# Cross-attention: nine adjacent tiles pooled, normalization on GpSimd, output bias in the residual

**Profile.** How to read it: one execution, slowest core, us unless ns; L and a number is a source line. 1 busy time by engine, 2 the same in 40 slices (tenths; PEclk the granted TensorE clock), 3 DMA queues, 4 the chain that set the end, 5 groups by cost and what they waited for, 6 DMA issues and landing times. The chain is left out here.

```text
span 7099.7 us, 121205 instructions
## 1 busy us (share of the span) xinstructions
PE 5495.5 (77%) x41473; PEld 3328.8 (47%) x41473; DVE 4255.4 (60%) x8682; ACT 2687.9 (38%) x3382; POOL 1605.1 (23%) x1474
## 2 busy tenths in 40 slices
PE   4777599999999996317777738999999999999631
PEld 3555354455544544215555425555555555555411
DVE  4555576667666763544444446666666666666348
ACT  1222154545544552212222224444544545445310
POOL 1000000000000002212222213444544444445100
PEclk8777698989988996657777768999999999999865
DMA  1111212121212100314434203333333333333000
GB/s 34 29 31 27 61 32 59 30 59 41 48 31 58 49 9 3 74 40 105 98 89 107 44 14 98 94 88 88 94 92 88 91 90 93 91 89 79 7 0 12
DMA packets 330711, 420.51 MB, mean 59 GB/s; under 512 B 95432, under 2 KB 213072, under 8 KB 328144
## 3 DMA queue, kind: packets, MB, share of 16 engines
q1 hardware_dynamic: 328912, 407.29, 24.0%
q10 hardware_dynamic: 1280, 6.56, 0.4%
HBM read 160.55 MB, written 95.70 MB: 36 GB/s over the span
## 5 line engine op out<-in xcount | busy, mean ns | idle before, releaser
L2645 DVE TENSOR_REDUCE c_maxima<-c_psA 128x1 f32<-128x512 f32 (+1 forms) x3328 | 2081.3, 665 | 946.7 <-PE c_psA L2434 909.7
L2302 ACT ACTIVATE YT<-c_psS 128x1024 f32<-128x1024 f32 (+1 forms) x1664 | 1703.2, 1024 | 1499.6 <-PE c_psS L2460 800.0
L2434 PE MATMUL c_psA<-c_KS,c_QS 96*128 96x512 f32 (+1 forms) x4096 | 1244.5, 391 | 128.5 <-DVE c_KP L2622 62.2
L2222 POOL TENSOR_TENSOR c_sums<-c_sums,YT 128x1024 f32<-128x1024 f32 x384 | 909.2, 2368 | 664.5 <-ACT YT L2302 652.0
L2434 PEld LDWEIGHTS c_psA<-c_KS,c_QS 96*128 96x128 f32 x4096 | 715.4, 199 | 360.0 <-DVE c_KP L2622 102.6
L2477 PE MATMUL c_psO<-YT,XO 128*32 128x256 f32 (+1 forms) x9984 | 805.3, 395 | 0.7 <-ACT YT L2302 0.5
L2460 PE MATMUL c_psS<-c_QS,c_KS 98*128 98x512 f32 (+1 forms) x1664 | 643.3, 469 | 33.1 <-issue 32.5
L2464 PE MATMUL c_psS<-c_QS,c_KS 98*128 98x256 f32 (+1 forms) x3328 | 627.6, 311 | 21.7 <-issue 21.7
L2464 PEld LDWEIGHTS c_psS<-c_QS,c_KS 98*128 98x128 f32 (+1 forms) x3328 | 451.4, 187 | 277.8 <-issue 194.6
L2460 PEld LDWEIGHTS c_psS<-c_QS,c_KS 98*128 98x128 f32 (+1 forms) x1664 | 258.1, 195 | 364.8 <-issue 262.0
L2477 PEld LDWEIGHTS c_psO<-YT,XO 128*32 128x32 f32 (+1 forms) x9984 | 231.4, 109 | 338.3 <-issue 267.4
(11 more groups left out here) (301 smaller groups left out, 7213.3 us busy)
## 6 DMA issues: line engine op xcount, KB each, us to landing
c_KS<-c_KP SPq DMA_DIRECT2D x1536, 64.0 KB, 2.0
c_KS<-c_KP SPq DMA_DIRECT2D x768, 72.1 KB, 2.1
c_KS<-c_k_parts SPq DMA_DIRECT2D x48, 800.5 KB, 10.7
c_k_parts<-c_KP SPq DMA_DIRECT2D x16, 1601.0 KB, 5.7
a_KS<-a_k_parts SPq DMA_DIRECT2D x48, 512.0 KB, 7.1
a_QS<-a_q_parts SPq DMA_DIRECT2D x48, 512.0 KB, 13.5
c_QS<-c_q_parts SPq DMA_DIRECT2D x192, 128.0 KB, 2.6
c_q_parts<-c_QP SPq DMA_DIRECT2D x80, 256.0 KB, 2.0
```

The source lines that it names most:

```text
L2222: nc.gpsimd.tensor_tensor(sums[:, :, :], before, E[:, (k * KT + q) % ER, :, :], ALU.add).then_inc(added, 1)
L2302: nc.scalar.activation(E[0:n, (k * KT + kt) % ER, :, :], psS[0:n, (k * KT + kt) % SR, :, :], ACT.Exp, scale=scale).then_inc(exped, 1)
L2434: ins = mm(psA[:, slot, j * n:j * n + n], QS[0:MAX_AT, slot_q, g if small else 0, hh, qt * P:qt * P + P], KS[0:MAX_AT, slot_k, g if small ...
L2645: nc.vector.tensor_reduce(maxima[:, qt, heads[0]:heads[0] + len(heads), c], src, AX.X, ALU.max).then_inc(free[job[0]], 1)
```

**Timings so far.**

| what | value |
|---|---|
| time, median of 3 runs | 7102.06 us (7087.21 to 7117.91) |
| the profiled execution's own time | 7101.4 us |
| its span in the profile | 7099.7 us |
| mean granted TensorE clock, share of full speed | 0.847 |
| TensorE busy, whole span | 5495.5 us (77%) |
| VectorE busy, whole span | 4255.4 us (60%) |
| ScalarE busy, whole span | 2687.9 us (38%) |
| GpSimd busy, whole span | 1605.1 us (23%) |
| GpSimd's adds of exponentials, 128x1024 (L2222), mean | 2368 ns |
| VectorE's subtraction, 128x512 (L2622), mean | 571 ns |
| 1100 to 1500 us, in c0: TensorE busy | 382.04 of 400 us, clock 0.91 |
| 4700 to 5100 us, in c1: TensorE busy | 366.51 of 400 us, clock 0.98 |

**Reference program.**

```python
q = einsum('bsc,hcd->bhsd', xn, wq)            # 256 queries per batch
k = einsum('btc,hcd->bhtd', yn, wk)            # 1601 context rows per batch
v = einsum('btc,hcd->bhtd', yn, wv)
a = softmax(einsum('bhsd,bhtd->bhst', q, k) * D ** -0.5, axis=-1)
o = einsum('bhst,bhtd->bhsd', a, v)
o = o.transpose(0, 2, 1, 3).reshape(B, S, H * D)
x_out = x + o @ li1_w + li1_b                  # output projection, bias, residual
```

**Patch.** In c1 the pooled tiles become 0 to 8, so that GpSimd makes eight adds per step instead of seven and TensorE sums four tiles by itself instead of five. The multiplication of Y by the inverted sums moves from VectorE to GpSimd in both calls; the spread buffer gets room for all four groups, so that the two halves need not wait for one another. In c1 GpSimd does it after the step's adds and after the next step's maxima are ready, and the output projection moves from the place of tile 8 to that of tile 12. The matmul that added the output bias is gone: before the loop TensorE makes the bias rows once in a bank of PSUM, and VectorE adds them to the whole residual in eight pieces. In c0 the projection of the next batch's keys and queries moves from the first to the second group step of a batch. Some conditions on the last turn of the loop are written with new flags (one_on, two_on).

```diff
     if small:
-        Q_AT, KEYS_AT, VALUES_AT, UNIT_STEPS, VALUE_STEPS = 1, (0, 4), (0, 4), (0,), (2,)
+        Q_AT, KEYS_AT, VALUES_AT, UNIT_STEPS, VALUE_STEPS = 1, (0, 4), (0, 4), (1,), (2,)
     else:
         Q_AT, KEYS_AT, VALUES_AT, UNIT_STEPS, VALUE_STEPS = 1, (0, 7), (3, 5), (0, 1, 2, 3), (0, 1, 2, 3)
-    OUT_AT = 8
+    OUT_AT = 8 if small else 12
     ROWS_AT = 11
...
     AHEAD = 1 if small else 2
-    pooled = () if small else (0, 1, 3, 4, 6, 7, 9, 10)
+    pooled = () if small else tuple(range(9))
     ADDS = len(pooled) - 1
...
                 self.batch_of_unit = made // NG
             self.out = self.g == 0 and k > 0
+            self.one_on, self.two_on = (not (last and k // NG + n >= TB) for n in (1, 2))
             self.made, self.made_fills = made % 2, t * (UNITS // 2) + made // 2
...
         den = sb("den", [P, T])
         rden = sb("rden", [P, T])
-        spread = sb("spread", [P, 2, T])
+        spread = sb("spread", [P, NG, T])
         q_parts = nc.dram_tensor(f"{name}_q_parts", [2, P, 2, T], F32, kind="Internal").ap()
...
         residuals_summed = None if small else sem("residuals_summed")
         inverted = sem("den_inverted")
+        spread_made = sem("den_spread")
         normed = sem("normed")
...
                 def step(t, k, last):
                     at = At(t, k, last)
-                    if at.g == (2 if small else 0) and not last:
+                    if at.g == (2 if small else 0) and (at.two_on if small else at.one_on):
                         n = k // NG + (2 if small else 1)
...
                             jobs = [ring.take(), ring.take()]
                             if small:
-                                stack_batch(at.u, at.made, unit_jobs + jobs, NG * KT * at.b if k > 0 else None)
+                                stack_batch(at.u, at.made, unit_jobs + jobs, NG * KT * at.b + KT)
                             else:
...
                     if u == 0:
                         ring.take(VJ)
-                ring.take(NM + ROW_JOBS + EARLY)
+                ring.take(NM + ROW_JOBS + EARLY + 1)
                 step(0, 0, False)
...
                     nc.gpsimd.tensor_copy(xq[:, :], r.QT[:, bass.ds(b * T, T)]).then_inc(q_copied, 1)
+
+                def normalize(b):
+
+                    for g0 in (0, 2):
+                        wait_apart(pool, r, spread_made, 2 * b + g0 // 2 + 1)
+                        nc.gpsimd.tensor_tensor(Y[:, g0:g0 + 2, :], Y[:, g0:g0 + 2, :], spread[:, g0:g0 + 2, :],
+                                                ALU.mult).then_inc(normed, 1)
+                        wait_apart(pool, r, normed, 2 * b + g0 // 2 + 1)
...
                 def step(t, k, last):
                     at = At(t, k, last)
+                    if small and at.out:
+                        normalize(at.b - 1)
                     for q in pooled[1:]:
...
                             source(at.b + 1)
                             wait_apart(pool, r, q_copied, at.b + 2)
-                    if small and at.g == 1 and not last:
+                    if not small and at.out:
+                        wait_apart(pool, r, max_ready, at.s + 2)
+                        normalize(at.b - 1)
+                    if small and at.g == 1 and at.two_on:
                         wait_apart(pool, r, high_made, UJ * (at.b + 1) + 3)
...
                     body(t, False)
                 body(TURNS - 1, True)
+                normalize(B - 1)
...
                         for pair in range(2):
                             values_of(pair, 0)
-                ring.take(NM + ROW_JOBS + EARLY)
+                ring.take(NM + ROW_JOBS + EARLY + 1)
                 exp(0, 0, 0)
...
                 def output(b):
-                    pe.wait_ge(normed, b + 1)
+                    pe.wait_ge(normed, 2 * (b + 1))
                     slot = take()
...
                         out = psA[:, slot, qt * C:qt * C + C]
                         for g in range(NG):
-                            mm(out, Y[:, g, qt * P:qt * P + P], wo[:, g, :], start=g == 0, stop=False)
-                        ins = mm(out, r.onesr[0:1, 0:P], bo[0:1, :], start=False, stop=True)
+                            ins = mm(out, Y[:, g, qt * P:qt * P + P], wo[:, g, :], start=g == 0, stop=g == NG - 1)
+                    ins.then_inc(full[slot], 1)
+
+                def bias_rows():
+
+                    slot = take()
+                    for c in range(0, BANK, C):
+                        ins = mm(psA[:, slot, c:c + C], r.onesr[0:1, 0:P], bo[0:1, :], start=True, stop=True)
                     ins.then_inc(full[slot], 1)
...
                         if pooled and q not in pooled and q > 0:
                             tile_sums(at, k, q)
+                        if at.out and q == OUT_AT == KT - 1:
+                            output(at.b - 1)
                         if pooled and q == KT - 1:
...
                         if at.values and q in VALUES_AT:
                             values(0 if small else (k + 1) % NG, VALUES_AT.index(q), at.value_batch % 2)
-                        if at.out and q == OUT_AT:
+                        if at.out and q == OUT_AT < KT - 1:
                             output(at.b - 1)
...
                     pe.wait_ge(free[job[0]], emptied(job))
                 pe.wait_ge(cleared, n_clear)
+                bias_rows()
                 score(0, 0, 0, 0, 0)
...
             def _(dve):
                 ring = Ring(SLOTS, jobs_of_turn + PAD)
-                order = Order(dve, vec, LAST + TB * 3)
+                order = Order(dve, vec, LAST)
                 clear = Order(dve, cleared)
...
                         wait_apart(dve, r, inverted, b + 2)
                     for g in (g0, g0 + 1):
-                        ins = nc.vector.stream_shuffle(spread[:, g - g0, :], rden[:, :], [D + g if small else g] * 32)
-                    order.link(ins)
-
-                def normalize(g0):
-
-                    ins = nc.vector.tensor_mul(Y[:, g0:g0 + 2, :], Y[:, g0:g0 + 2, :], spread[:, :, :])
-                    if g0 == 0:
-                        order.link_apart(ins, r)
-                    else:
-                        ins.then_inc(normed, 1)
+                        ins = nc.vector.stream_shuffle(spread[:, g, :], rden[:, :], [D + g if small else g] * 32)
+                    ins.then_inc(spread_made, 1)
...
                     nc.vector.tensor_tensor(dest[:, rows, :], psA[:, job[0], 0:T].rearrange("p (t c) -> p t c", t=QT),
                                             resid[:, rows, :], ALU.add).then_inc(free[job[0]], 1)
+
+                def add_bias():
+
+                    job = ring.take()
+                    if residuals_summed is not None:
+                        dve.wait_ge(residuals_summed, 1)
+                    dve.wait_ge(full[job[0]], filled(job))
+                    rows = psA[:, job[0], :].rearrange("p (t c) -> p t c", c=C)
+                    for n in range(0, NT, BANK // C):
+                        tiles = resid[:, n:n + BANK // C, :]
+                        ins = nc.vector.tensor_tensor(tiles, rows, tiles, ALU.add)
+                    ins.then_inc(free[job[0]], 1)
+                    dve.wait_ge(free[job[0]], emptied(job))
...
                         if at.out and q in (3, 5):
                             spread_sums(at.b - 1, q - 3)
-                        if at.out and q in (4, 6):
-                            normalize(q - 4)
                         if at.next_step and q == MAX_SLOTS:
...
                 place_maxima(0, 0)
                 take_maxima(max_jobs[0:EARLY])
+                add_bias()
                 step(0, 0, False)
...
                 for g0 in (0, 2):
                     spread_sums(B - 1, g0)
-                    normalize(g0)
                 output(B - 1)
```

**Outcome.** Change in run time: -3.8%.

| | before | changed |
|---|---|---|
| median | 7094.64 us (7059.64 to 7117.91) | 6816.37 us (6814.06 to 6848.78) |
| ratio to before | | 0.9621 (95% interval 0.9578 to 0.9664) |
| the profiled execution's own time | 7101.4 us | 6848.78 us |
| span in the profile | 7099.7 us | 6847.1 us |
| TensorE busy | 5495.5 us | 5328.1 us |

The two profiled spans differ by 252.6 us: c0 gives 151.1 us, c1 107.9 us, and all else takes 6.4 us more. Most of the gain lies in the stage for which almost none was forecast.

The account below looks back on a forecast made before the run. It took TensorE to be near its limit in both cross-attentions; savings of 55, 35, 17 and 22 us less 14 us of new costs made 115 us, giving 6988 us, range 6925 to 7050.

Parts of the forecast that it names:

- the first cross-attention was counted as nearly unchanged: Whole kernel: the change was said to act mostly in the second cross-attention, the one that pools on GpSimd.
- the bias matmuls: Both cross-attentions: the matmuls adding the output bias leave; up to 38 us saved, 22 counted.
- the new costs: Both stages: eight residual additions of 0.6 us before each loop, two slower normalizations at each end; 14 us lost.
- near its limit: Both cross-attentions: TensorE was said to be kept near its limit.
- the held operation: Second cross-attention: VectorE's 128x8 operation on the maxima, 2178 ns, is held by GpSimd's add of tile 9 or 10.
- its price: Second cross-attention: TensorE's wait for the held operation goes, 0.86 us in each of 64 steps, 55 us saved.
- the value matmuls: Second cross-attention: their wait for VectorE's normalization, 13.8 us over 50 steps, goes; 17 us saved.
- A tile sum less: Second cross-attention: TensorE sums one tile fewer per step, 0.65 us, of which some overlaps; 35 us saved.
- The rival of a slower kernel: Second cross-attention: back-to-back adds lag, exponentials and output wait 1.5 us per step; about 7140 us, slower 0.05.

Follow-up runs that it names:

- its second: The changed kernel measured once more, unaltered: median 6863.57 us, ratio 0.9641 to the kernel before.

**Why the prediction missed the time, and where it was right.**

The forecast was 6988 us (6925 to 7050), faster, by some 115 us; the kernel came out at 6816.37 us, 278 us faster, below the range.

**The step that failed: the first cross-attention was counted as nearly unchanged.** The sum gave it half of the bias matmuls less half of the new costs, some 4 us. It gained 151.1 us in one trace and 138.6 in another. That the projection of the next batch's keys and queries moves there from the first to the second group step of a batch was not priced at all, and no reason was given. This move is the main cause of the measured gain: put into the kernel before by itself, it took the time from 7101.34 to 6982.54 us, 119 us, of which 115.5 lie in this stage.

What it removed there is read from the traces. The first group step of a batch also finishes the batch before, so VectorE had work for both there. TensorE waited for VectorE's maxima by up to 1.2 us at a time, 25.2 us in all from 900 to 2450 us, and its granted clock fell to 0.50 in all fourteen such steps, for 3 to 24 us each. The one step that finishes a batch without projecting kept the clock. Of the 290 us at half clock in this stage, 181 lay in these steps and 109 at the loop's turns; with the move alone it is 48 us, all at the turns. An estimated 121 us, half of the difference, are thus the clock's, which is about the whole gain. The trace of before showed it: two stretches of 400 us there had the clock at 0.91 and 0.87, in a stage with TensorE busy for 95% of the time. A busy share of 95% was read as "near its limit", and the clock beside it was not read.

Taking the same move out of the changed kernel cost 99.5 us against its first median and 52.3 against its second, but in another way. The crowded steps kept their clock, with 3 us at half clock; the restacking transfers ran over the loop's turns instead, where TensorE's gaps added up to 57.8 us in place of 25.4 and 167 us were spent at half clock in place of 41. So the two parts of what the move does are each seen in one of the two kernels, and not in the same size in both.

**Right: the held operation.** In the second cross-attention VectorE's 128x8 operation on the maxima took 2178 ns and ended with the GpSimd add beside it, as the prediction read it. With tiles 0 to 8 pooled it takes 171 ns. With nine tiles pooled but the adds of tiles 9 and 10 kept, it takes 2176 ns again. The Trainium skill (SBUF — State Buffer, "SBUF: two separate sides") says that a VectorE instruction with two SBUF inputs and a GpSimd instruction that reads SBUF exclude each other, for the whole of whichever instruction starts first. The traces agree: the small operation has two SBUF inputs and ends with the add, while the reduction right ahead of it, with one input, takes 178 ns before and 179 after. The multiplication of Y, with two SBUF inputs as well, took 2048 ns on VectorE in this stage before the change and 681 ns in the first cross-attention, where nothing is pooled.

**Mis-sized: its price.** It was put at 55 us, TensorE's direct wait of 0.86 us in 64 steps. With nine tiles pooled and only the late adds put back, the stage takes 99 to 109 us longer at full clock, an estimate with half of the half-clock time taken off: 1.55 to 1.70 us per step. In the step looked at, 0.92 us of it is the direct wait, 0.30 us passes while the matmuls behind it wait for VectorE's delayed reductions, and 0.35 us behind a delayed copy. In wall time 28 to 68 us were given back in that stage, since TensorE stood at half clock there for 142 and 221 us in two traces of the changed kernel, against 85 before. The stage gained 107.9 us in one trace and 78.6 us in the other, against the 111 that its terms of the forecast come to (55 + 35 + 17, half of 22, less half of 14). That the first is close is luck: a price too low by 44 us is made up by 17 us that did not come (below) and by 28 us of half clock that nobody forecast. What brings these stretches about is not settled: they lie at different places in different executions.

**Wrong: 17 us for the value matmuls.** They were to stop waiting for VectorE once it no longer multiplies Y. They wait as long as before, 13.9 us in 53 steps against 13.8 in 50. The inversion and the spreading stay on VectorE at that place.

**Smaller misses: the rest.** A tile sum less was put at 35 us; the product behind a tile sum starts 0.45 us after it, 29 us in 64 steps. The bias matmuls were put at 22 us of at most 38. At full clock the output projection with bias kept TensorE for 3.00 us before its next matmul, and without bias for 1.98 us in the second cross-attention and 1.81 us in the first: 16 + 19 us in 16 batches each. The new costs at the stages' ends were put at 14 us; all that lies outside the two stages grew by 6.4 us. They were priced from a mean of 571 ns that mixes two shapes; a 128x512 operation of VectorE alone took 689 ns there, but in a row they follow at 0.60 us, and the eight additions take 4.9 us in each stage. For the second cross-attention the parts add up: 99 + 29 + 16 = 144 us, against 136 and 147 us gained there at full clock in the two traces.

**The rival of a slower kernel did not come.** In it the adds would lag the tiles and hold the small operation as before. The eight adds run 2.5 us apart at the densest, and in the step looked at the last ends 0.73 us before the small operation. ScalarE's exponentials do wait for an add 31 times, 37.3 us in all, but TensorE waits for exponentials by some 5 us in the whole stage, not by 1.5 us per step.

**Not separated.** Moving the normalization to GpSimd in the first cross-attention can't be told from nothing once the projection is moved: 1638.1 us with it on VectorE, 1628.8 and 1641.3 us on GpSimd. Without that move the other parts of the change do take 68.6 us off this stage (1779.9 to 1711.3 us), as the first steps of batches then keep the full clock: 3 us at half clock in them in place of 181, while the turns have 167 in place of 109. Which of the parts does it was not tried.

**What to carry to other kernels.**

Read the granted clock next to the busy share, stage by stage: TensorE 95% busy at clock 0.90 was not at its limit here. In the first cross-attention the short waits for VectorE's maxima took 25 us, and the 181 us at half clock in the same steps cost an estimated 90. A job with slack of a whole step belongs in a step where the engine that serves TensorE has no other extra work, and away from the loop's turn if it sends transfers. Price a held operation by all that stands behind it on its engine, not by the first wait alone.

**What the runs showed of the hardware.**

At the loop's turn in the first cross-attention TensorE idles 3.9 to 4.4 us in the changed kernel, for which the profile names no awaited instruction, and 9.2 to 10.4 us with the projection put back, where the restacking transfers run at that moment; the two differ in this at all of the six turns looked at. The Trainium skill (Runtime: NRT & Kernel Launch, "Instruction fetch mechanics") says that a taken branch to a target outside the engine's instruction window makes the sequencer fetch it by DMA before it can go on. The traces agree: at all 42 turns of the seven traces TensorE's first matmul comes 1.5 to 1.8 us after the end of a transfer of 16 KB on the first of the profile's two instruction queues (q8). In the changed kernel this transfer starts 1.3 to 1.9 us into the gap, and with the projection put back 6.2 to 7.1 us into it, so the added time passes before the fetch. In the kernel before, the restacking ran on into three of the six gaps; there the fetch starts 6.8, 1.9 and 2.3 us into gaps of 9.65, 4.81 and 5.32 us, and the other three gaps are 4.0 to 4.4 us long. So transfers at the turn lengthen the gap, but not always by as much; that the fetch queues behind them fits this, and no run tried it by itself.

The same code in the second cross-attention took 2124.2 to 2169.8 us in four traces, and 2059 to 2070 us in each with half of the half-clock time taken off. A difference of 30 us between two kernels that share this code says nothing by itself.
